# Grouped attention: the output product of the head three back moved ahead of the scores in each step

**Profile.** How to read it: one execution, slowest core, us unless ns; L and a number is a source line. 1 busy time by engine, 2 the same in 40 slices (tenths; PEclk the granted TensorE clock), 3 DMA queues, 4 the chain that set the end, 5 groups by cost and what they waited for, 6 DMA issues and landing times. The chain is left out here.

```text
span 1383.1 us, 25335 instructions
## 1 busy us (share of the span) xinstructions
PE 1270.9 (92%) x7593; PEld 1112.0 (80%) x7593; DVE 1099.3 (79%) x2320; ACT 808.4 (58%) x1898; POOL 654.1 (47%) x730
## 2 busy tenths in 40 slices
PE   2999999999999999976999999879999978999995
PEld 2888888888888788864688888769999967888884
DVE  6888888887888888855577988758888858889885
ACT  3877777777777777743544434257777743344331
POOL 2555555554555555533111576545555534443340
PEclk8999999999999999998999999989999999999998
DMA  5000000000000197604200354379999963223123
GB/s 188 28 17 1 1 21 17 1 1 22 17 1 1 79 417 226 196 10 133 76 16 11 127 161 147 112 234 347 343 337 343 336 219 99 66 78 95 54 61 130
DMA packets 109545, 164.83 MB, mean 119 GB/s; under 512 B 12000, under 2 KB 65664, under 8 KB 109440
## 3 DMA queue, kind: packets, MB, share of 16 engines
q1 hardware_dynamic: 100992, 144.66, 31.0%
q0 software_dynamic: 6144, 16.79, 3.7%
q10 hardware_dynamic: 2304, 2.10, 0.4%
HBM read 107.92 MB, written 68.55 MB: 128 GB/s over the span
## 5 line engine op out<-in xcount | busy, mean ns | idle before, releaser
L1435 POOL TENSOR_TENSOR gqa_prob<-gqa_prob,gqa_rinv 128x128 f32<-128x128 f32 (+3 forms) x260 | 215.7, 860 | 207.5 <-DVE gqa_rinv L1610 207.5
L964 POOL TENSOR_TENSOR lin_q<-lin_q,lin_rn 128x512 f32<-128x512 f32 x64 | 68.6, 1072 | 230.3 <-DVE lin_rn L1072 229.5
L1488 ACT ACTIVATE gqa_prob<-ps,gqa_nmax 128x128 f32<-128x128 f32 (+3 forms) x260 | 133.8, 528 | 47.8 <-DVE gqa_nmax L1582 47.8
L1428 POOL TENSOR_TENSOR gqa_t<-gqa_swap,sinr 128x512 f32<-128x512 f32 x80 | 103.8, 1301 | 45.5 <-ACT gqa_swap L1474 44.4
L1582 DVE CUSTOM_DVE_ANT_0 ps<-ps,mask 128x128 f32<-128x128 f32 (+3 forms) x260 | 119.4, 519 | 7.1 <-PE ps L114 6.8
L112 PE MATMUL ps<-lin_w_hi,xT_hi 128*128 128x512 f32 x256 | 102.3, 399 | 8.9 <-PEq L1796 6.4
L1620 DVE TENSOR_TENSOR gqa_pT_lo<-ps,gqa_pT_hi 128x512 fp32r<-128x512 f32 (+1 forms) x198 | 106.0, 586 | 0.2 <-ACT gqa_pT_hi L1498 0.2
L1845 POOL TENSOR_TENSOR ex_wd_lo<-ex_fetched,ex_wd_hi 128x256 fp32r<-128x256 f32 x76 | 56.2, 739 | 98.6 <-ACT ex_wd_hi L1867 98.6
L114 PE MATMUL ps<-lin_w_hi,xT_lo 128*128 128x512 f32 x256 | 100.7, 393 | 0.0
L113 PE MATMUL ps<-lin_w_lo,xT_hi 128*128 128x512 f32 x256 | 100.6, 393 | 0.0
L112 PE MATMUL ps<-ex_x_hi,ex_wgu_hi 128*128 128x256 f32 x304 | 93.1, 306 | 5.0 <-DVE ex_x_lo L1887 4.9
(11 more groups left out here) (287 smaller groups left out, 4325.0 us busy)
## 6 DMA issues: line engine op xcount, KB each, us to landing
ex_fetched<-expert_weights SPq DMA_DIRECT2D x79, 384.0 KB, 5.3
ex_rows<-expert_rows SPq DMA_DIRECT2D x80, 256.0 KB, 5.2
expert_out<-ex_y SPq DMA_DIRECT2D x76, 256.0 KB, 5.2
expert_rows<-cos_sin SPq DMA_DIRECT2D x36, 512.0 KB, 6.1
rt_area<-expert_rows SPq DMA_DIRECT2D x64, 128.0 KB, 2.1
expert_weights<-in_weg SPq DMA_DIRECT2D x32, 128.0 KB, 2.6
expert_weights<-in_weu SPq DMA_DIRECT2D x32, 128.0 KB, 2.7
expert_weights<-in_wed SPq DMA_DIRECT2D x32, 128.0 KB, 2.8
```

The source lines that it names most:

```text
L964: nc.gpsimd.tensor_tensor(at, at, rn[:, t, :].unsqueeze(2).to_broadcast([P, GH, LIN_D]), ALU.mult).then_inc(sig.qn_done, 1)
L1428: nc.gpsimd.tensor_tensor(t2[:, r % 2, :], swap[:, r % 2, :], sinr[:, batch * S:(batch + 1) * S], ALU.mult).then_inc(t2_done.sem, 1)
L1435: last = nc.gpsimd.tensor_tensor(at, at, rinv[:, n % 2, i:i + 1].to_broadcast([P, (i + 1) * P]), ALU.mult)
L1488: nc.scalar.activation(prob[:, n % 2, off[i]:off[i + 1]], score(n, i), ACT.Exp, bias=nmax[:, n % 2, i:i + 1], scale=-1.0, accum_out=rsum[: ...
```

**Starting point.**

- median of 3 runs: 1378.14 us (1374.88 to 1378.2)
- profiled execution, its span: 1384.94 us, 1383.1 us
- busy in the span: TensorE, VectorE, ScalarE, GpSimd: 92%, 79%, 58%, 47%
- TensorE in one step: from the first score to the first output product: 411.15 to 413.06 us
- from the first output product to the first transpose: 413.06 to 414.91 us
- from the first transpose to the next q projection: 414.91 to 415.95 us
- from that projection to its last matmul's start: 415.95 to 417.19 us
- x2, from its first to its second accumulation's last addend on VectorE: 420.02 to 425.66 us
- high part of q on ScalarE, mean: 634 ns

**Reference program.**

```python
q = rope((x @ wq) by head); k = rope((x @ wk) by head); v = (x @ wv) by head
k = jnp.repeat(k, HQ // HKV, axis=1); v = jnp.repeat(v, HQ // HKV, axis=1)
scores = jnp.einsum('bhqd,bhkd->bhqk', q, k) / jnp.sqrt(jnp.float32(D))
scores = jnp.where(causal, scores, jnp.float32(-1000000000.0))
attn = jax.nn.softmax(scores, axis=-1)
o = jnp.einsum('bhqk,bhkd->bhqd', attn, v)
x = resid + o.transpose(0, 2, 1, 3).reshape(B, S, HQ * D) @ wo
```

**Modification.** The output product of head s-3 goes ahead of the scores of head s-1 on TensorE, and behind x2 where a step has one. ScalarE writes the outputs' high part ahead of the exponents, VectorE their low part ahead of the maxima. VectorE's cosine product of q, the low part of v and the addition of x2 come ahead of the maxima too. The transposes, and the pT parts on ScalarE and VectorE, stay last in a step. The order of the PSUM banks follows TensorE's.

```diff
 # program(s): the order of TensorE
-            return k + [("q", s)] + v + [("s", s - 1)] + x2 + [("o", s - 3), ("t", s - 2)]
+            return k + [("q", s)] + v + x2 + [("o", s - 3), ("s", s - 1), ("t", s - 2)]
...
 # ScalarE
                             values(g, values_at(s))
+                        high_out(g, s - 3)
                         exponents(g, s - 1)
                         if s % REP == 0:
                             high(g, "k", s // REP)
                         high(g, "q", s)
-                        high_out(g, s - 3)
                         transposed(g, s - 2)
...
 # VectorE
                             cosines(g, "k", s // REP)
-                        maxima(g, s - 1)
                         cosines(g, "q", s)
                         if values_at(s) is not None:
                             values(g, values_at(s))
                         if s % REP == REP - 1:
                             add_x2(g, s // REP - 1)
+                        low_out(g, s - 3)
+                        maxima(g, s - 1)
                         if s % REP == 0:
                             add(g, "k", s // REP)
                         add(g, "q", s)
...
                         low(g, "q", s)
-                        low_out(g, s - 3)
                         transposed(g, s - 2)
```

**After the run.** Run time went up by 9.2%.

The changed kernel takes 1505.18 us (median, 1502.45 to 1506.85) against 1378.17 us for the kernel before, measured beside it: a ratio of 1.0916, 95% interval 1.0877 to 1.0954, 127 us more. It was forecast to be slower, at 1484 us.

A forecast was written before the change was run, and what follows sets the result against it. It took TensorE as the bound in the grouped attention, with a new ring of dependences closing once a step: 6.3 us more in each of 16 groups, 101 us, or 106 with odd weight conversions, giving 1484 us (range 1450 to 1516).

The forecast's parts named there:

- The bound and the small gain: Grouped attention: TensorE bounds, busy 552.7 of 570.0 us; at most the scores' 9.9 us wait for q's low part goes.
- The ring: Plain step, one output product to the next through the other engines: 9.8 us in series, against TensorE's own 6.2 us.
- the low part of q, taken as 0.92 us: Link between q's high part and pT in the chain from product to product: about 0.92 us.
- The 0.4 us put down for signals: Last link of the chain from product to product: some 0.4 us for signals, beside 1.60 us for pT.
- The step with the projection of k: Step that begins a batch: k's parts lengthen the chain from product to product to about 10.4 us.
- the step in which the projection of four heads' outputs (x2) covers the wait: Step with x2 ahead of the outputs: its 5.6 us cover the wait, and TensorE needs 11.9 us.
- The group of four steps: Grouped attention after the change: 2 x 9.8 + 10.4 + 11.9 = 41.9 us, 6.3 us more than before.
- The group before: Four steps of the grouped attention in the kernel before the change: 35.6 us, sixteen such groups in the stage.
- The step that failed: Total for the grouped attention: 6.3 us more in each of 16 groups, 101 us, or 106 with odd weight conversions.
- 5 us for odd work: Room for the odd weight conversions, which takes the added time from 101 to 106 us.
- The way to the other side: Output product: pT's low part mostly lands early, only 9.9 us of waits vanish, about 1368 us; faster by over 0.3%: 0.03.

**Why the prediction was right, and where its sum was off.**

The main cause: in the new order each output product waits for the low part of the transposed probabilities, which stands behind nearly everything that ScalarE and VectorE do after the previous product. So a ring of dependences, from one product through the other engines' lists to the next product, sets the pace of each step. With the product reading a constant in place of those probabilities, and nothing else changed, the kernel took 1389.66 us in place of 1505.18: 115.5 of the 127 us hang on that one wait, as time and as TensorE's clock.

- **The bound and the small gain: right.** The prediction said that the most to be won was the scores' wait for the low part of q, 9.9 us in the stage. That wait did go (2.6 us are left, at the start), and a wait of 100.8 us for the probabilities' low part took its place.
- **The ring: right in kind, a little long.** The prediction added up the links of the ring in a plain step to 9.8 us; the trace shows 9.24 and 9.36. The term that was most off is the low part of q, taken as 0.92 us from the kernel before; the next instruction follows it after 0.61 us here (its median length fell from 989 to 692 ns). The 0.4 us put down for signals had no row behind them: the probabilities' low part and the signal together took 1.75 us, not 2.0. The step with the projection of k was put at 10.4 us and took 10.37; the step in which the projection of four heads' outputs (x2) covers the wait was put at 11.9 and took 11.88.
- **The group of four steps: two errors that nearly cancel.** The group after was put at 41.9 us; with the clock held up most take about 40.65. The group before was put too high too: 35.6 us is the 570 us of the stage over 16, while the sixteen groups, from product to product, add up to 560.7 us, 35.0 each, and to 655.1 us, 40.9 each, with the clock held up. So a group grew by 5.9 us, and the prediction had 6.3.
- **The step that failed: the sum priced the wait as time only.** It had 101 us for sixteen groups and 5 us for odd work, and no term for TensorE's clock. At each of the nine waits of 3.5 to 3.9 us, and at some of the shorter ones, the granted clock fell to 0.50, and the product behind, a link of the ring, ran slow: behind a wait of 3.79 us it took 3.82 us to its high part in place of 2.05. In the second half of each loop, where no projection of v shortens the wait, most groups took 43 to 45 us in place of 40.65. With idle matmuls in the waits the clock stayed at 0.98 to 1.00 and the kernel took 1471.16 us: 34 us were the clock, and 92 us over the kernel before are left for the ring, not 101 to 106. Too much for the one and nothing for the other made 106 of 127; that the forecast of 1484 us came within 21 us of the result is in part luck, as its errors pull opposite ways.
- **The way to the other side did not happen.** It needed the probabilities' low part to land early; it was waited for 46 times, 100.8 us in all, and writing it ahead of q's parts moved the time only to 1472.74 us.

Neither half explains the loss by itself. TensorE's order alone took 1605.86 us and the lists of ScalarE and VectorE alone 1650.32 us, one run each, both slower than the two together. With TensorE's order alone TensorE waited 61.8 us for the outputs' late low part and 54.6 us for the late cosine product; with the lists alone it waited 132.6 us for the low part of q. So the moves on ScalarE and VectorE were needed for TensorE's order; what seems to be missing is a step of slack between the probabilities' low part and its product, which no run tried.

The Trainium skill says (TensorE: Matmul & The Clock Gate, HAM oscillation — how this bites in real kernels) that in a kernel whose bursts of matmuls were each followed by a wait, there for DMA, the engine was throttled again in the wait and every next burst began at the slow clock. This trace agrees for the long waits: 0.50 granted behind one of 3.79 us, and 1.00 over the same 140 us once the waits were filled, where the changed kernel had 0.90. It did not happen at every wait here: five of 2.35 to 2.48 us left the clock at 1.00.

**What to carry to other kernels.**

Before an operation is moved ahead on an engine that runs its list in order, follow the ring from that operation through the other engines' lists back to itself, and add it up: here the slack between the probabilities' low part and the product went, and 9.24 us in series replaced a plain step of 6.8 to 7.7 us. Price a new wait on TensorE twice, once as time and once as clock, and if it can't be removed, fill it with matmuls into a bank that is about to be overwritten (34 us here). Reorder all engines that share the step together, and check the banks' order with them: half of such a change can be worse than the whole, as both halves were here.

**What the runs showed of the hardware.**

The same subtraction on VectorE (128x512, q's low part) had a median of 989 ns before, 692 ns in the changed kernel and 1532 ns with the probabilities' part written ahead of it, by where it falls beside GpSimd's products. In the last of these VectorE's busy time rose by 44 us (1156.2 against 1112.3 us), which probably cost part of that variant's gain. The Trainium skill (SBUF — State Buffer, SBUF: two separate sides) says that a VectorE instruction with two SBUF inputs and a GpSimd instruction that reads SBUF take turns at a shared pair of ports; the three durations are in keeping with it. With the probabilities' part ahead, a subtraction that began at 139.17 us, just behind the start of a GpSimd product (139.12 to 140.16 us), ended 0.55 us after that product; in the changed kernel the subtraction began first (467.17 us), took 0.69 us, and the GpSimd product that began during it took 1.07 us, where those of the same shape had a median of 0.62 us in the kernel before. No run here varied GpSimd's work alone, so this cause was not tested.
